# New step orders on four engines in the recurrent layer of a two-layer kernel

**Profile.** The page is one execution under the profiler, slowest core; times in us unless marked ns, Lnnn a source line. Parts: engine busy times, 40 slices in busy tenths (PEclk is TensorE's granted clock), DMA queues, the critical chain, the costliest instruction groups (busy, mean ns, idle before and its releaser), DMA issues.

```text
span 590.1 us, 21915 instructions; the slowest of 8 cores (584.6 to 590.1 us)
## 1 busy us (share of the span) xinstructions
PE 516.3 (87%) x9533; PEld 336.5 (57%) x9533; DVE 408.6 (69%) x680; ACT 374.1 (63%) x639; POOL 301.1 (51%) x333
## 2 busy tenths in 40 slices
PE   0797869967798899899899989989998998999995
PEld 0353343435466576566667657666765766766552
DVE  6889915485787778768777876877887686325137
ACT  2327869765556775767677576767657664467544
POOL 1000020039659667856866785786678578642001
PEclk9999989997589999999999999999999999699998
DMA  8900000000000000000000000000000002300000
GB/s 226 311 6 1 1 1 1 0 2 3 2 4 3 3 4 3 2 3 4 3 4 2 4 2 4 3 2 4 4 3 3 3 4 74 92 2 1 2 1 36
DMA packets 5376, 12.30 MB, mean 21 GB/s; under 512 B 480, under 2 KB 2592, under 8 KB 4896
## 3 DMA queue, kind: packets, MB, share of 16 engines
q1 hardware_dynamic: 5280, 10.89, 6.0%
HBM read 10.37 MB, written 0.52 MB: 18 GB/s over the span
## 4 chain that ended last, share of the span: by engine, by line
PE 55%; DVE 13%; issue 8%; ACT 8%; POOL 2%; DVEq 0%; SPq 0%; ACTq 0%; POOLq 0%
PE bank L398 41%; PE wide L398 13%; DVE ks L905 2%; DVE aw L888 2%; DVE al L891 2%; ACT aw L783 1%; ACT at L775 1%; ACT at L707 1%; DVE st L1015 1%; PE bank L403 1%; DVE gm L975 1%; DVE sumt L927 1%; DVE small L930 1%; POOL kq L1092 1%; ACT L668 1%
## 5 line engine op out<-in xcount | busy, mean ns | idle before, releaser
L1092 POOL TENSOR_TENSOR kq<-kq,dec 128x512 f32<-128x512 f32 x96 | 115.1, 1199 | 58.6 <-PE bank L398 56.2
L398 PE MATMUL wide<-xn,packs 128*128 128x512 f32 x128 | 67.0, 649 | 4.0 <-SPq L109 2.9
L398 PE MATMUL bank<-kq,ks 128*32 128x32 f32 (+2 forms) x2944 | 66.1, 209 | 3.4 <-POOL ks L1095 3.0
L398 PEld LDWEIGHTS bank<-kq,ks 128*32 128x32 f32 (+1 forms) x2944 | 54.2, 119 | 21.0 <-issue 8.1
L1095 POOL TENSOR_TENSOR ks<-ks,dec 128x256 f32<-128x256 f32 x96 | 64.9, 676 | 0.0
L1080 POOL TENSOR_TENSOR o<-o,q 128x512 f32<-128x512 f32 x16 | 22.5, 1404 | 77.1 <-ACT o L818 77.1
L813 ACT ACTIVATE dl<-bank 128x128 f32<-128x128 f32 x64 | 17.8, 279 | 59.5 <-PE bank L398 59.3
L1092 POOL TENSOR_TENSOR kq<-kq,al 128x512 f32<-128x512 f32 x16 | 24.6, 1535 | 55.2 <-PE bank L398 55.2
L398 PEld LDWEIGHTS bank<-gm,akk 32*32 32x32 f32 (+1 forms) x2432 | 37.5, 113 | 15.2 <-issue 7.3
L1015 DVE SCALAR_TENSOR_TENSOR st<-st,etot,bank 128x128 f32<-128x128 f32 x48 | 16.4, 341 | 40.9 <-PE bank L398 40.9
L398 PE MATMUL bank<-gm,akk 32*32 32x16 f32 (+2 forms) x2432 | 42.9, 189 | 0.3 <-issue 0.2
(11 more groups left out here) (270 smaller groups left out, 1301.0 us busy)
## 6 DMA issues: line engine op xcount, KB each, us to landing
packs<-in_packs SPq DMA_DIRECT2D x1, 2104.0 KB, 17.9
z_wab<-in_wab SPq DMA_DIRECT2D x1, 1152.0 KB, 11.9
kst<-in_w SPq DMA_DIRECT2D x1, 1024.0 KB, 13.7
vs<-in_w SPq DMA_DIRECT2D x1, 1024.0 KB, 15.4
z_x_tok<-in_x SPq DMA_DIRECT2D x2, 256.0 KB, 5.9
z_x_chan<-in_x_t SPq DMA_DIRECT2D x1, 512.0 KB, 9.7
at<-in_w SPq DMA_DIRECT2D x1, 512.0 KB, 3.7
cq<-in_w SPq DMA_DIRECT2D x1, 512.0 KB, 3.6
```

Of the source, the lines that this page charges most:

```text
L398: return nc.tensor.matmul(out, lhsT, rhs, start=start, stop=stop, **tile)
L1092: G.tensor_tensor(x, x, ahead[:, part].unsqueeze(1).unsqueeze(3).to_broadcast([P, 2, n // 2, h]), ALU.mult).then_inc(lup, 1)
```

**Starting point.**

| what | before |
|---|---|
| time, median of 3 runs | 598.15 us (595.96 to 606.72) |
| profiled execution: its own time / span of its slowest core | 592.01 us / 590.1 us |
| PE busy, matmuls | 516.3 us, 87% |
| DVE / ACT / POOL busy | 408.6 / 374.1 / 301.1 us |
| chain that ended last: PE / DVE / ACT / POOL / issue | 55% / 13% / 8% / 2% / 8% |
| mean granted TensorE clock of the eight cores | 0.963 to 0.973 |

**Computes.**

```python
q = scale ** 2 * _rmsn(short_conv(x @ Wq.T, wq_conv), EPS_QK)   # k alike, v without the norm
g = -exp(A_log) * softplus(x @ Wfa.T @ Wfb.T + dt_bias)
beta = sigmoid(x @ Wb.T)
def step(S, inputs):                       # 1,024 tokens, for each head
    S = S * exp(g_t)[..., None]
    kv = einsum('bhd,bhdv->bhv', k_t, S)
    S = S + k_t[..., None] * (b_t[..., None] * (v_t - kv))[:, :, None, :]
    return S, einsum('bhd,bhdv->bhv', q_t, S)
out = _rmsn(out, EPS_NORM) * o_norm_w * sigmoid(x @ Wga.T @ Wgb.T)
s = out @ Wo.T
# ffn: 4 experts, up (128 -> 512), exact gelu, down (512 -> 128), the expert with the largest logit is taken
x = x + s * silu(ffn(xn))
```

**Change tried.** Only the lists of names change; every step computes what it did. Of the unread products, TURN keeps H0b and H1c and drops H4a (seven times), FILL keeps j5c and drops j14c and H0u, LAST drops H0a, H8a, H8c and H8d and gains H0c: 32 in all become 20. On TensorE, Ka, Kb, G6 and M4 of an item pass from the end of its own turn to the head of the next, where L1a goes ahead of M4, and L1b between C0d and C0s; L0a and L0b of the next item go ahead of M0 and M2. On ScalarE, the table load h6, the square Q, the SiLU Sv and the table load e3 now stand together ahead of the copies X6, Ka, Kb and G6. On VectorE, G0 ends a turn and Y0 comes after L0, L1 and -C1s. GpSimd's order is the same in a cycle, with its cut elsewhere.

```diff
--- before.py
+++ after.py
@@ -129,38 +129,39 @@
 
 
 TURN = {
-    "pe": """L1a -C0d -C0s L1b -C1r +Pa -C1d Va H0b -C1s -C2r X1 -C2d L2a -C2s -C3r +Pk G1 -C3d L2b L3a -C3s -C4r
-        -C4d H1c -C4s L3b -C5r X2 -C5d Vb -C5s +Pq -C6r L4a -C6d G2 -C6s L4b -C7r L5a -C7d X3 Pg -Oa
-        -Ob G3 +Pv L5b X4 L6a H4a G4 L6b -Na X5 -Nb G5 +M0 +L0a +M2 +L0b -Wa -Wb X6 Ka Kb G6 +M4""".split(),
-    "act": """-C0d Sv e3 L1 -C1d +Ba +Ue -C2d +Ul X1 -C3d H +Pk Va -C4d L2 +F h4 -C5d L3 +Sk X2 Vb -C6d +Pq L4
-        -C7d +Z X3 Pg -Oa +Sq e5 -Ob +Pv L5 X4 +Q L6a L6b -Na X5 -Nb h6 X6 Ka Kb G6""".split(),
-    "dve": """-C0s -C1r G0 Y0 L0 -C1s -C2r L1 -C2s -C3r +E -C3s G1 -C4r +T01 -C4s +T02 -C5r +T03 L2 Y1 -C5s -C6r
-        L3 -C6s G2 -C7r +T11 Y2 +T12 +T13 L4 +D G3 +Sq Y3 +T21 L5 +T22 G4 +T23 Y4 L6a L6b +Dq -Ra
-        -Rb G5 -Wa Y5 -Wb +M3 Eg +M4 Eq""".split(),
-    "pool": """L1a L1b L2a L2b L3a L3b L4a L4b L5a -Oa -Ob L5b L6a L6b +L0a +L0b +J""".split(),
+    "pe": """-Ka -Kb -G6 L1a M4 -C0d L1b -C0s -C1r +Pa -C1d -C1s Va -C2r H0b -C2d L2a X1 -C2s -C3r +Pk G1 -C3d
+        L2b -C3s L3a -C4r H1c -C4d -C4s L3b Vb -C5r X2 -C5d -C5s +Pq -C6r L4a -C6d G2 -C6s L4b -C7r
+        L5a -C7d X3 Pg -Oa -Ob G3 +Pv X4 L5b L6a G4 L6b -Na X5 -Nb G5 +L0a +L0b +M0 +M2 -Wa -Wb X6""".split(),
+    "act": """-h6 Q Sv e3 -X6 -Ka -Kb -G6 -C0d L1 -C1d +Ba +Ue -C2d +Ul H X1 Va +Pk -C3d +F -C4d h4 L2 Vb -C5d X2
+        +Sk +Z L3 +Pq -C6d -C7d L4 X3 Pg -Oa +Sq e5 -Ob +Pv X4 L5 L6a -Na X5 L6b -Nb""".split(),
+    "dve": """L0 L1 -C1s Y0 -C2r -C2s -C3r +E -C3s G1 -C4r +T01 -C4s +T02 -C5r +T03 L2 Y1 -C5s -C6r G2 -C6s L3
+        -C7r +T11 +T12 Y2 +T13 L4 +D G3 +Sq Y3 +T21 L5 +T22 G4 +T23 L6a Y4 +Dq L6b -Ra -Rb G5 -Wa
+        -Wb Y5 +M3 Eg Eq +M4 C0s C1r +G0""".split(),
+    "pool": """L2b L3a L3b L4a L4b L5a -Oa -Ob L5b L6a L6b +L0a +L0b +J +L1a +L1b +L2a""".split(),
 }
 FILL = {
-    "pe": """Pa u0 b u1 l0 u2 Pk d0 u3 d1 u4 l1 u5 u6 d2 u7 l2 j5c Pq d3 d4 u8 d5 u9 d6 d7 d8 u10 u11 d9 u12 Pv
-        d10 u13 d11 l3 u14 d12 u15 d13 d14 j14c d15 M0 x L0a H0u M2 L0b M4""".split(),
-    "act": """Ba Ue b Ul v0 v1 v2 m0 Pk v3 v4 e0 m1 F v5 v6 v7 Pq v8 w0 v9 h1 Sk m2 Sq v10 Z v11 Pv w1 Q v12 v13
-        v14 m3 v15 h2 w2 w3 x""".split(),
-    "dve": """E T01 T02 T03 T11 T12 T13 Sq D Dq T21 T22 T23 s0 b x M3 M4""".split(),
-    "pool": """L0a L0b J x""".split(),
+    "pe": """u0 Pa b u1 Pk l0 u2 u3 d0 u4 u5 d1 l1 u6 Pq d2 j5c d3 u7 d4 u8 l2 u9 d5 Pv u10 d6 u11 d7 d8 d9 l3
+        u12 d10 u13 d11 d12 d13 u14 u15 d14 d15 M0 M2 L0a L0b x""".split(),
+    "act": """Ba b Ue Ul v0 Pk v1 v2 v3 v4 m0 e0 F v5 Pq m1 v6 v7 v8 v9 h1 Sk w0 Pv Sq m2 v10 v11 w1 v12 v13 m3 Z
+        v14 w2 v15 h2 w3 x""".split(),
+    "dve": """b E T01 T02 T03 T11 T12 T13 T21 Dq T22 D T23 Sq s0 M3 x M4 G0""".split(),
+    "pool": """L0a L0b L1a x J L1b L2a""".split(),
 }
 LAST = {
-    "pe": """-C0d H0a -C0s -C1r L1a L1b -C1d -C1s H0b -C2r -C2d X1 H1a -C2s L2a -C3r H1b -C3d H1c -C3s L2b L3a
-        -C4r G1 -C4d Va L3b -C4s X2 -C5r L4a -C5d G2 -C5s L4b -C6r Vb -C6d X3 -C6s L5a z0 L5b -C7r
-        G3 -C7d u16 Pg -Oa X4 -Ob G4 -Na u17 d16 -Nb u18 X5 L6a L6b u19 d17 G5 -Wa d18 u20 X6 -Wb Ka
-        u21 Kb d19 u22 G6 d20 C0d d21 C0s z1 u23 C1r u24 C1d l4 C1s u25 C2r d22 C2d d23 C2s u26 C3r
-        d24 C3d l5 C3s u27 l6 C4r u28 C4d d25 C4s u29 C5r u30 C5d d26 C5s d27 C6r d28 C6d u31 C6s
-        d29 C7r l7 d30 C7d d31 Oa Ob Na Nb H8a H8c H8d Wa Wb""".split(),
-    "act": """-C0d L1 -C1d -C2d X1 H h7 -C3d L2 Sv -C4d Va y0 X2 L3 -C5d -C6d Vb X3 L4 -C7d Pg -Oa X4 z0 v16 -Ob
-        L5 z1 v17 e8 -Na v18 L6a X5 v19 e9 L6b -Nb v20 Ka v21 X6 Kb w4 G6 v22 C0d v23 C1d v24 C2d
-        v25 w5 m4 v26 C3d m5 v27 m6 C4d C5d v28 v29 C6d v30 v31 e10 m7 w6 C7d Oa w7 Ob Na Nb h11 y1""".split(),
-    "dve": """-C0s -C1r G0 -C1s Y0 -C2r L0 -C2s -C3r L1 -C3s -C4r G1 -C4s L2 Y1 -C5r L3 -C5s G2 -C6r Y2 -C6s L4
-        -C7r G3 Y3 G4 Y4 L5 -Ra L6a G5 -Rb Y5 -Wa Eg -Wb y0 L6b Eq C0s C1r C1s C2r C2s C3r C3s C4r
-        C4s C5r C5s C6r z1 C6s C7r s1 Ra Rb Wa y1 Wb""".split(),
-    "pool": """L1a L1b L2a L2b L3a L3b L4a L4b L5a L5b -Oa -Ob L6a L6b Oa Ob""".split(),
+    "pe": """-Ka -Kb -G6 M4 -C0d L1a -C0s L1b -C1r H0b -C1d -C1s H0c X1 -C2r L2a -C2d H1a -C2s L2b G1 -C3r H1b
+        H1c -C3d L3a -C3s L3b -C4r Va -C4d -C4s X2 L4a -C5r Vb -C5d G2 -C5s L4b L5a -C6r X3 -C6d
+        -C6s z0 L5b -C7r G3 -C7d u16 Pg X4 -Oa -Ob u17 -Na d16 u18 G4 L6a X5 d17 u19 d18 -Nb -Wa u20
+        G5 L6b d19 X6 u21 Ka -Wb u22 G6 Kb d20 z1 C0d u23 C0s u24 l4 C1r u25 C1d d21 C1s l5 C2r d22
+        C2d d23 C2s d24 C3r u26 C3d u27 C3s l6 C4r d25 C4d d26 C4s u28 C5r u29 C5d u30 C5s u31 C6r
+        l7 C6d d27 C6s d28 d29 C7r d30 C7d d31 Oa Ob Na Nb Wa Wb""".split(),
+    "act": """-h6 Q Sv -X6 -Ka -Kb -G6 -C0d L1 -C1d X1 -C2d H h7 -C3d y0 L2 L3 -C4d Va X2 -C5d Vb L4 -C6d X3 -C7d
+        Pg L5 v16 -Oa X4 v17 e8 -Na v18 -Ob L6a v19 e9 X5 -Nb v20 L6b v21 X6 Ka v22 w4 G6 Kb C0d v23
+        z1 v24 m4 z0 C1d m5 C2d v25 w5 C3d v26 v27 C4d v28 m6 C5d v29 v30 C6d w6 v31 e10 m7 C7d w7
+        Oa Ob Na Nb h11 y1""".split(),
+    "dve": """Y0 L0 -C1s -C2r L1 -C2s G1 -C3r Y1 -C3s -C4r L2 L3 -C4s -C5r G2 -C5s L4 -C6r Y2 -C6s -C7r G3 Y3 L5
+        Eq G4 -Ra L6a Y4 -Wa -Rb G5 Y5 Eg -Wb y0 L6b C0s C1r C1s C2r C2s C3r C3s C4r C4s C5r C5s z1
+        C6r C6s C7r s1 Ra Rb Wa y1 Wb""".split(),
+    "pool": """L2b L3a L3b L4a L4b L5a L5b -Oa -Ob L6a L6b Oa Ob""".split(),
 }
 
 def l1_attention(nc, xn, s_acc, y_out, beta, square, masks, packs, e, x1, out):
```

**Forecast.** The prediction took TensorE to bound the turns, busy 55.62 of 60 us. Savings of 3 us, 1 us and 5.5 us, about 9.5 us off 598.15 us, gave 589 us, with a range of 579 to 600 us.

**After the run.** The edit cost 3.6% of the run time.

The changed kernel takes 625.84 us (median of 4 runs, 615.46 to 631.53) against 597.06 us before: 1.0365 times the time, with a 95% interval of 1.0257 to 1.0472. It is slower.

The account below looks back on a forecast made before the run.

Parts of the forecast that it names:

- The twelve unread products: Dropping them saves some 0.45 us each: about 3 us for seven in full turns, 1 us for fill and last turn.
- The wait of M4: At the turn's end, products waited for gam 1.25 us each; L1a ahead covers about 0.5 us a turn.
- the gap ahead of chunk 0's d product: L1b between C0d and C0s covers 0.37 us; with M4 about 0.8 us a turn, 5.5 us over seven.
- Of the rest of the gaps I expect nothing: other reorderings give and take.: TensorE's other gaps, of about 3.7 us idle in a 50 us turn, were to bring no gain.
- How it could end slower: Late ScalarE copy, 14 us more against 9.5 less, plus a falling clock: about 610 us; slower by over 2% had 0.05.
- for want of the dropped products: Without these products the clock falls in two further stretches, at 3.5 us for each such 10 us.
- ScalarE brings its copy X6 late: A square, a SiLU and two table loads ahead make the copy 2 us late each turn: 14 us more.
- the clock of 0.75 from 500 us on: Granted clock before the change, cited with 0.65 from 160 us as precedent for a clock falling without the dropped products.
- 0.05 for slower: Chance given to the whole kernel ending slower by over 2%; faster by over 2% had 0.34, within 2% 0.61.

**Why the prediction was wrong.**

It forecast 589 us, in a range of 579 to 600; the kernel takes 625.84 us against 597.06.

**Main cause.** The new orders make TensorE stop for 1.8 to 4.2 us at places where it did not, and with such a stop its granted clock is at the lower level for 7 to 20 us. The larger part comes from one tie in the turns. VectorE's third softplus step (an addition of two SBUF operands, 1.22 us) and GpSimd's multiplication behind step L2b now often begin within 0.01 us of each other. Where GpSimd is first, VectorE's step takes 2.22 us, the new state st of the serial pass is late, TensorE's gap ahead of chunk 4's first product is 1.81 us in place of 0.67 to 0.81, and the turn takes 54 to 57 us in place of 51 to 52. This happened in 8 of 48 turns, none to two to a core, and the slowest core counts. On one core two such turns make 11 of the 22 us that it lost. With chunk 3's s product put ahead of L2b on TensorE, which puts the two instructions 0.84 us or more apart, no such turn was left, and the ratio to the kernel before fell from 1.0365 to 1.0110: about 15 us, though the interval of the first figure (1.0257 to 1.0472) leaves that between 9 and 22. One of the two executions behind 1.0365 also had two cores at a third clock level, told below, which is worth some 4 of the 15 us (an estimate: 8 us on one of two executions).

**The rest, 1.1%.** It lies in the last turn: from the last item's step M0 to the end the median core takes 112.6 us in place of 105.0. TensorE stops inside a product for 1.9 to 4.2 us, waiting for nothing that the kernel wrote. The traces tie the stop to the fetch of its code: on every core it ends 1.3 to 1.6 us after a 16 KB block of code has landed. It moved, and came into the kernel before too, when 36 earlier instructions were taken out of that kernel (last stretch 110.9 us); and it became rarer and shorter without the weight copies. With those gone and the tie undone the ratio was 1.0047 (0.9993 to 1.0101), and three of the four cores without the stop took 103.8 to 103.9 us for the last stretch.

**The twelve unread products, counted as 3 us and 1 us off.** This step had the wrong sign. With these products alone taken out of the kernel before, it took 602.88 us, 1.1% longer: the full turns stayed within 0.7 us of their length, and the last stretch lost 5.9 us with the moved stop. The 0.45 us of a product shows at most in the last two full turns (50.3 and 50.6 us in place of 50.9 and 51.0), and is worth less than what the removal shifted.

**The wait of M4 and the gap ahead of chunk 0's d product, counted as 5.5 us off.** The waits did go: the products of M4 waited 3.4 us for VectorE's tile gam in place of 13.8. But the 1.25 us a turn was a mean that no turn showed. Of the 13.8 us, 10.6 were one wait of some 5.3 us in the fill, counted both for the weight load and for the product; in the turns the product waited 0.37 us or nothing, and together with the 0.37 us ahead of the d product that is what a turn could give. The product's 5.2 us in the fill became 1.3 to 1.5, yet fill and first turn together took 102.5 us in place of 102.1. In the turns other waits took the place of the closed ones: the s products of chunks 1, 4 and 5 wait 0.37 us each for ScalarE's copy. A full turn went from about 51.0 to about 51.5 us, although it holds one unread product less.

**"Of the rest of the gaps I expect nothing: other reorderings give and take."** This is the step that failed. It took gaps as times that add up and cancel. The new places of L2b and of chunk 3's s product beside VectorE's softplus steps were not looked at (which of the moves made the tie was not isolated), and the price of a gap was taken as its length. A gap 1.0 us longer cost 3 to 6 us, since the clock fell with it.

**How it could end slower.** Here the prediction named a falling clock, which was right, but for want of the dropped products, which the kernel before without them refutes for the turns, and at 3.5 us for each of two stretches. It put first that ScalarE brings its copy X6 late, at 14 us; TensorE waited for ScalarE for no longer than 0.5 us at any time from 180 to 480 us. It read the clock of 0.75 from 500 us on as a sign of too little work, and did not ask what a stop of TensorE may cost: on the core of that row a gap of 1.5 us begins at 501.5 us, and the fall follows at 505.0 us. Its 0.05 for slower was far too low.

**What stays open.** What lets the clock fall is known only in part. On core 2 of the changed kernel the last turn's fall begins 3.9 us ahead of the stop, behind two gaps of 1.2 and 1.1 us, and on core 5 the first of two falls there comes with no gap over 0.5 us in the 8 us ahead of it; so do two falls of 10.2 us in the turns of the kernel with the tie undone and without copies. The same gap of 1.5 us can go with a fall or without: on core 5 of the kernel before a gap of 1.48 us in the last turn cost nothing, on cores 2 and 3 the same gap was followed by 10.2 us at the lower level. Open too is why the code comes too late at this one block, and whether moving the fetch on purpose, by code length alone, would bring the last turn back: that was not tried.

**What to carry to other kernels.**

In a kernel whose TensorE is over 90% busy at full clock, price a reordering by the longest gap it can open, not only by the sum of the gaps it closes: here closing waits that were priced at 0.8 us a turn was outweighed by one gap that grew from 0.7 or 0.8 to 1.8 us in one turn of six. Before moving a step, look which VectorE and GpSimd instructions with SBUF operands will begin at the same time, and give one of them a lead (0.84 us or more here; in the kernel before a lead of 0.14 to 0.26 us kept VectorE's step at 1.22 us); an exchange of two steps did it here. And look at all cores and several executions: a tie shows as a spread (24 us among the cores, of which part is the third clock level told below), which one core's profile hides.

**What the runs showed of the hardware that was not expected.**

- A fall of the granted clock lasts longer than its cause: 1.81 us of gap went with 6.8 to 13.7 us at the lower level, 2.2 to 4.2 us with mostly 17.1 us. In the turns it begins between 0.8 us ahead of the gap's end and 2.2 us behind it, in the last turn mostly inside the gap.
- Taking 36 instructions out of TensorE's code, far ahead of the place, opened stops of 1.2 to 2.9 us inside product groups, where the longest had been 1.3 us. An unread product still has a place in the code's blocks.
- All 54 stops of over 1 us in which TensorE waited for nothing in the profile, inside a product group, from 484 to 545 us in the traces of the eight kernels, ended 1.0 to 1.6 us after a 16 KB block of code had landed, by the packets' times.
- Cores 4 and 5 of the changed kernel's profiled execution show a third level of the granted clock. Stretch of core 5, columns as above:

```profile
200.00:250.00 50.00, 48.35 (x1089) 34.11 (x1079) 35.44 (x58) 32.66 (x57) 29.69 (x35) 0.81 0.01 3
```

It held from 92 us to 252 us, with falls to the lower level between, on these two cores alone, and put them about 8 us behind at their first M0 (131.7 and 132.2 us, the others 121.9 to 126.1). So about 8 us of core 5's 620.1 us are this and not the tie; in another execution of the changed kernel, 615.46 us, no core is at so low a mean clock (0.920 to 0.956). The page TensorE: Matmul & The Clock Gate of the Trainium skill names under "Seeing it yourself" a limit at 13/16 of the clock, 81.2%, that takes a whole die. The level agrees with this row; here two cores of a die of four had it.
